# Joining the high and low relation weights: one 512-column matmul in the collecting stage

### What does this kernel compute?

```
h = relu(layernorm(x));  x = x + attention(h, src, dst)          # 8 heads, softmax over the edges of a node
h = relu(layernorm(x))                                           # 12500 x 256
gate = sigmoid(h[src] . gate_weight[type])                       # 16 relations
msg  = (h[src] @ weight[type]) * edge_weight * gate              # weight: 16 x 256 x 256
x    = x + relu(segment_sum(msg, dst))
```

### What was edited?

The two weight tiles become one, `w_both`, in which the 256 high and the 256 low columns of a relation and half lie next to each other. `transform` issues one matmul of 512 columns for high sums x both weights, into all 512 columns of the bank, and one of 256 columns for low sums x high weights into columns 0 to 255: 2 matmuls in place of 3. The columns 256 to 511 then hold high sums x low weights, and have to be added: ScalarE's `take_small` copies them into `product` (where it copied the whole product before) and counts up the new semaphore `small_got`; VectorE's new `take_product`, after `places` and before `prepare`, waits for it, adds columns 0 to 255 and counts up `product_got`. The writers of the weights and the general path only change their slices.

```diff
-        w_hi = keep("w_hi", [P, C, R, D], F32R)
-        w_lo = keep("w_lo", [P, C, R, D], F32R)
+        w_both = keep("w_both", [P, C, R, 2, D], F32R)
...
-                nc.vector.tensor_tensor(w_lo[:, :, rels, :], staged[part % 2][:, :, :, :],
-                                        w_hi[:, :, rels, :].bitcast(F32), ALU.subtract).then_inc(w_lo_got, 1)
+                nc.vector.tensor_tensor(w_both[:, :, rels, 1, :], staged[part % 2][:, :, :, :],
+                                        w_both[:, :, rels, 0, :].bitcast(F32), ALU.subtract).then_inc(w_lo_got, 1)
...
-                nc.scalar.copy(w_hi[:, :, part_rels[part], :], staged[part % 2][:, :, :, :]).then_inc(w_hi_got, 1)
+                nc.scalar.copy(w_both[:, :, part_rels[part], 0, :], staged[part % 2][:, :, :, :]).then_inc(w_hi_got, 1)
...
+            def take_product(g):
+                rows = rows_in(g)
+                dve.wait_ge(small_got, g + 1)
+                nc.vector.tensor_tensor(product[0:rows, :], o_ps[g % 2][0:rows, 0:D], product[0:rows, :], ALU.add
+                                        ).then_inc(product_got, 1)
...
                 if w == 0 and 0 <= g - 2 < GROUPS:
                     places(g - 2)
+                    take_product(g - 2)
...
-            def take_product(g):
+            def take_small(g):
                 act.wait_ge(o_put, g + 1)
                 wait(act, sum_put, g)
                 rows = rows_in(g)
-                nc.scalar.copy(product[0:rows, :], o_ps[g % 2][0:rows, 0:D]).then_inc(product_got, 1)
+                nc.scalar.copy(product[0:rows, :], o_ps[g % 2][0:rows, D:2 * D]).then_inc(small_got, 1)
...
                 if w == 0 and 0 <= g - 2 < GROUPS:
-                    take_product(g - 2)
+                    take_small(g - 2)
...
-                        for n, (s, weights) in enumerate(((s_hi, w_hi), (s_hi, w_lo), (s_lo, w_hi))):
-                            last = nc.tensor.matmul(o_ps[g % 2][0:rows, 0:D], s[v][:, c, rel, 0:rows], weights[:, c, rel, :],
-                                                    start=rel == 0 and c == 0 and n == 0,
-                                                    stop=rel == R - 1 and c == C - 1 and n == 2)
+                        nc.tensor.matmul(o_ps[v][0:rows, :], s_hi[v][:, c, rel, 0:rows],
+                                         w_both[:, c, rel, :, :].rearrange("p n d -> p (n d)"),
+                                         start=rel == 0 and c == 0, stop=False)
+                        last = nc.tensor.matmul(o_ps[v][0:rows, 0:D], s_lo[v][:, c, rel, 0:rows], w_both[:, c, rel, 0, :],
+                                                start=False, stop=rel == R - 1 and c == C - 1)
```

More of the change, by code:

```diff
@@ L207, in build @@
         hidden(nc, x, agg_rows, src, dst, etype, eweight, wo, bo, wgate, wrel, x1_rows, h_rows, base_rows, ident, iota_row,
-               iota_col, eps, irregular, uneven, w_hi, w_lo, src_list, key_list, weight_list, type_list, place, low_shift,
+               iota_col, eps, irregular, uneven, w_both, src_list, key_list, weight_list, type_list, place, low_shift,
                low_base)
-        collect(nc, h_rows, x1_rows, iota_wide, w_hi, w_lo, src_list, key_list, weight_list, type_list, place, low_shift,
+        collect(nc, h_rows, x1_rows, iota_wide, w_both, src_list, key_list, weight_list, type_list, place, low_shift,
                 low_base, out)
         collect_any(nc, any_sems, h_rows, x1_rows, acc_rows, src, dst, etype, eweight, uneven, ident, iota_row, iota_col,
-                    w_hi, w_lo, out)
+                    w_both, out)
 def project(nc, sems, x, src, dst, wq, bq, wk, bk, wv, bv, hT_rows, kv_rows, run_flags, local_rows, end_rows, fault_rows,
@@ L1103, in hidden @@
 def hidden(nc, x, agg_rows, src, dst, etype, eweight, wo, bo, wgate, wrel, x1_rows, h_rows, base_rows, ident, iota_row,
-           iota_col, eps, irregular, uneven, w_hi, w_lo, src_list, key_list, weight_list, type_list, place, low_shift, low_base):
+           iota_col, eps, irregular, uneven, w_both, src_list, key_list, weight_list, type_list, place, low_shift, low_base):
     with ExitStack() as ctx:
@@ L1562, in _, with collect @@
                     list_turned(k - TURNS)
-def collect(nc, h_rows, x1_rows, iota_wide, w_hi, w_lo, src_list, key_list, weight_list, type_list, place, low_shift,
+def collect(nc, h_rows, x1_rows, iota_wide, w_both, src_list, key_list, weight_list, type_list, place, low_shift,
             low_base, out):
@@ L1609, in collect @@
         s_put, s_hi_got, s_lo_got = sem("s_put"), sem("s_hi_got"), sem("s_lo_got")
-        o_put, product_got = sem("o_put1"), sem("product_got")
+        o_put, small_got, product_got = sem("o_put1"), sem("small_got"), sem("product_got")
         place_got, sum_put, sums_got, result_got = sem("place_got"), sem("sum_put"), sem("sums_got_c"), sem("result_got")
@@ L2138, in _, with collect_any @@
             pe.nop(nofuse=True)
-def collect_any(nc, sems, h_rows, x1_rows, acc_rows, src, dst, etype, eweight, uneven, ident, iota_row, iota_col, w_hi, w_lo,
+def collect_any(nc, sems, h_rows, x1_rows, acc_rows, src, dst, etype, eweight, uneven, ident, iota_row, iota_col, w_both,
                 out):
@@ L2326, in body @@
                         for c in range(C):
-                            for n, weights in enumerate((w_hi, w_lo)):
+                            for n in range(2):
                                 last = nc.tensor.matmul(rel_ps[r % 2][:, 0:D], hcT[:, c, :],
-                                                        weights[:, c, r, :].bitcast(F32), start=c == 0 and n == 0,
+                                                        w_both[:, c, r, n, :].bitcast(F32), start=c == 0 and n == 0,
                                                         stop=c == C - 1 and n == 1)
```

### Where does the old version spend its time?

The page is one execution under the profiler, slowest core; times in us unless marked ns, Lnnn a source line. Parts: engine busy times, 40 slices in busy tenths (PEclk is TensorE's granted clock), DMA queues, the critical chain, the costliest instruction groups (busy, mean ns, idle before and its releaser), DMA issues.

```text
span 6265.5 us, 91210 instructions
## 1 busy us (share of the span) xinstructions
PE 5250.5 (84%) x30939; PEld 4587.7 (73%) x30939; DVE 4338.0 (69%) x8544; ACT 2916.6 (47%) x6143; POOL 3269.5 (52%) x3453
## 2 busy tenths in 40 slices
PE   7578778888887887767598999998999999989998
PEld 5466666666666666646588888888888888888888
DVE  7577777777777777767665666666666666666665
ACT  6455555545555555536443444443444444444443
POOL 0266666666666666622454455545555554555552
PEclk9777888787778778879899999999999999999999
DMA  7676767666676767656433333323333332333331
GB/s 237 202 217 209 217 210 217 212 212 214 210 217 209 218 209 216 213 156 197 146 88 85 85 86 86 87 82 86 86 88 85 85 88 84 88 85 86 88 87 55
DMA packets 405003, 912.06 MB, mean 146 GB/s; under 512 B 74887, under 2 KB 210536, under 8 KB 404258
## 3 DMA queue, kind: packets, MB, share of 16 engines
q0 software_dynamic: 214032, 672.86, 37.1%
q1 hardware_dynamic: 190502, 233.30, 11.5%
HBM read 806.08 MB, written 99.79 MB: 145 GB/s over the span
## 4 chain that ended last, share of the span: by engine, by line
PE 33%; another core or an unknown queue 7%; DVE 5%; issue 4%; ACT 3%; POOL 0%; DMA 0%; DVEq 0%; ACTq 0%; POOLq 0%
PE product_ps L1837 18%; PE s_ps L1824 13%; ACT hc_hi L1775 2%; DVE hc_lo L1717 2%; DVE s_lo L1725 2%; PE sum_ps_c L1848 1%; PE sum_ps_c L1852 1%; ACT s_hi L1782 1%; DVE hot L1712 1%; DVE picked L1696 0%; DVE logit L1700 0%; DVE chosen L1692 0%; ACT gate L1767 0%; DVE scale L1704 0%
## 5 line engine op out<-in xcount | busy, mean ns | idle before, releaser
L1670 POOL DMA_INDIRECT h_in<-h_rows,src_list x1661 | 1603.6, 965 | 1554.2 <-DVE hc_lo L1717 1117.1
L845 POOL DMA_INDIRECT kvg<-kv_rows,src_idx x1661 | 1579.5, 951 | 1010.6 <-issue 486.7
L1725 DVE TENSOR_TENSOR s_lo<-s_ps,s_hi 128x960 fp32r<-128x960 f32 x554 | 638.1, 1152 | 1042.6 <-ACT s_hi L1782 1003.5
L1837 PE MATMUL product_ps<-w_lo,s_hi 128*128 128x256 f32 x4448 | 1259.2, 283 | 53.9 <-issue 52.6
L1837 PE MATMUL product_ps<-w_hi,s_lo 128*128 128x256 f32 x4448 | 1257.4, 283 | 44.1 <-issue 42.0
L1837 PE MATMUL product_ps<-w_hi,s_hi 128*128 128x256 f32 x4448 | 1260.5, 283 | 40.1 <-issue 38.7
L1782 ACT CAST s_hi<-s_ps 128x960 fp32r<-128x960 f32 x554 | 533.7, 963 | 1339.4 <-remote 1179.8
L1046 PE MATMUL sum_ps<-kvg,onehot 128*128 128x264 f32 x3322 | 1038.9, 485 | 132.2 <-issue 75.3
L1046 PEld LDWEIGHTS sum_ps<-kvg,onehot 128*128 128x128 f32 x3322 | 808.3, 248 | 345.0 <-issue 160.7
L1824 PE MATMUL s_ps<-hot,hc_hi 128*128 128x480 f32 (+2 forms) x3324 | 891.2, 349 | 99.9 <-DVE hc_lo L1717 60.7
L1837 PEld LDWEIGHTS product_ps<-w_hi,s_lo 128*128 128x128 f32 x4448 | 839.9, 189 | 65.7 <-issue 64.3
(11 more groups left out here) (245 smaller groups left out, 6661.3 us busy)
## 6 DMA issues: line engine op xcount, KB each, us to landing
local_wide<-local_rows SPq DMA_DIRECT2D x119, 448.0 KB
kvg<-kv_rows,src_idx POOLq DMA_INDIRECT x1661
h_in<-h_rows,src_list POOLq DMA_INDIRECT x1661
kv_rows<-kv_two SPq DMA_DIRECT2D x48, 512.0 KB
x_in<-x_rows SPq DMA_DIRECT2D x139, 128.0 KB
out_rows<-x_in SPq DMA_DIRECT2D x139, 128.0 KB
agg_rows<-sums SPq DMA_DIRECT2D x119, 132.0 KB
hT_win<-hT_rows SPq DMA_DIRECT2D x119, 128.0 KB
```

The lines of the kernel that those rows point to most:

```text
L845: pool.indirect_dma_start(out=kv[u][:, t, 0:2 * D], out_offset=None, in_=kv_rows, in_offset=bass.IndirectOffsetOnAxis(ap=src_idx[:, i, t:t ...
L1670: pool.indirect_dma_start(out=h_in[:, q % HRING, t % 3, :], out_offset=None, in_=h_rows, in_offset=bass.IndirectOffsetOnAxis(ap=column(src ...
L1725: nc.vector.tensor_tensor(split(s_lo[v], w), built(s_ps[u]), split(s_hi[v], w).bitcast(F32), ALU.subtract).then_inc(s_lo_got, 1)
L1837: last = nc.tensor.matmul(o_ps[g % 2][0:rows, 0:D], s[v][:, c, rel, 0:rows], weights[:, c, rel, :], start=rel == 0 and c == 0 and n == 0, ...
```

### How long did it take before?

| | us |
|---|---|
| median of 3 runs (5500.15 to 5502.97) | 5501.84 |
| span of the profiled execution | 6265.5 |
| TensorE busy / weight loads | 5250.5 / 4587.7 |
| VectorE busy | 4338.0 |
| ScalarE busy | 2916.6 |
| GpSimd busy | 3269.5 |

### What did the forecast say?

TensorE was taken to bound the collecting stage, mostly through the product matmuls. Joining saves 29 us on the path, less 0.5 at the end, 28 in round figures: 5502 - 28 = 5474 us, range 5438 to 5512.

### Did it help?

Run time went down by 0.76%.

| | before, us | after, us |
|---|---|---|
| median of 4 runs each | 5501.91 (5500.15 to 5502.97) | 5461.18 (5457.74 to 5465.87) |
| ratio, with its 95% interval | 1 | 0.9924 (0.9910 to 0.9938) |

The change makes the kernel faster by 41 us (34 to 50), where 28 were forecast. The profiled execution after has a span of 5462.1 us, as long as its runs.

A forecast was written before the change was run, and what follows sets the result against it.

The forecast's parts named there:

- Step 1: Product matmuls: a joined 512-column matmul costs 0.233 us in place of 2 x 0.120, saving 31 us over 4448 pairs.
- fixed cost: Rival, product matmuls: the 13 ns above the columns is paid once per matmul, saving 59 us, 5443; chance 0.18.
- Step 2: Collecting stage: between 0.70 and nearly all of the product's 31 us saving is on the path; 29 us taken.
- Step 3: VectorE, once a group: the new add of the halves takes 0.41 us, hidden behind the first quarter's 24 product matmuls.
- Steps 4 and 5: Merge wait hidden except about 0.5 us once at the end; weights' preparation with another stride costs nothing, at most 3 us.
- that of no gain: Rival, product matmuls: time goes with columns, so a pair saves 0 to 0.0025 us, 5491 to 5502; chance 0.19.
- The slower one: Rival, first quarter of each group: VectorE's add stalls the second building step, 42 us slower, 5544; chance 0.09.

The follow-up runs named there:

- e3_grouped: Kernel after, with each quarter's eight 512-column matmuls issued first and then its eight 256-column ones: 5474.84 us, 0.9945 of before.
- e10_narrow_loads_before: Kernel before, with 64-column instead of 128-column weight loads in all product matmuls but a group's first and last: 5478.23 us, 0.9955 of before.
- second profile: Kernel before, unchanged, profiled once more: 5502.69 us, with a profiled span of 5501.1 us.
- e6_add1: Kernel after, with one further VectorE instruction (0.63 us) right before the add in each group: 5466.93 us, 0.9924 of before.
- e7_add3: Kernel after, with three further VectorE instructions (1.75 us) right before the add in each group: 5561.85 us, 1.0098 of before.
- e8_narrow_before: Kernel before, with 64 in place of 128 sums a group in both product and merge: 5532.25 us, 1.0042 of before.

### Why was the prediction right, point by point?

- *What bounds the kernel.* Right: TensorE holds 99% of the chain in both kernels, and its first row there is the product.
- *Step 1, joining.* Right: a 512-column start is followed after 233.1 ns, as in the project stage. The pair gave 33 us where 31 were predicted, since the two matmuls that are joined stood 120.3 ns apart in the mean, not 120. The term that was mis-sized stands beside it: the remaining 256-column matmul was taken as unchanged, and it gave 4 us (118.9 to 118.0 ns). The order is part of both: in `e3_grouped` the short ones lose 7 us again and the long ones 6.
- *The cause.* The prediction had no mechanism for the 7 ns, and weighed a fixed cost per matmul. `e10_narrow_loads_before` shows the load as the larger part of the gain, 24 of 41 us; the rest is open. The rule of 2.5 ns a matmul from the Trainium skill ("TensorE: Matmul & The Clock Gate", section "Back-to-back issue gap"), 11 us, came out too low: the runs show 7.4 ns a pair.
- *Step 2, the share on the path.* The upper end, 1, was right, and the reason for leaning to it in the main: the unnamed waits were of the first profile alone. The sizes held against each other there do not belong together, though: of the 764 us, 267 lay ahead of the collecting stage (its first building matmul starts at 3075.7 us in the first profile, at 2808.9 in the second), so the stage lost 497, not the 660 of its unnamed waits and issue.
- *The sum.* 28 us were forecast and 41 came (34 to 50). By the trace the product gave 37 where 29 stood, and building 6, which the forecast did not have; the later begin of the stage takes 4 of it back. Building was not changed, and what shortens it is not settled, so that part of the total is not the prediction's merit.
- *Step 3, the add.* Right: 405 ns (estimated 0.41), hidden; TensorE's idle time ahead of the building matmuls that wait for `hc_lo` is 32.5 us before (second profile) and 31.5 after. The room left is 0.93 us by the trace, more than the 0.42 forecast from the disturbed profile, and `e6_add1` and `e7_add3` bracket it between 0.63 and 1.75.

```profile
L1736 DVE TENSOR_TENSOR product<-product_ps,product x139: 403/405/425, 2849.9 to 5452.0; 128x256 f32<-128x256 f32 x138, 64x256 f32<-64x256 f32 x1
```

This is the add after: count, shortest, median and longest in ns, first and last start.

- *Steps 4 and 5.* The tail grew by 0.2 us (0.5 forecast). VectorE's writers of the weights kept their 2.34 us.
- *The rivals.* The interval excludes that of no gain. The fixed cost named 5443 and a spacing of 0.227; neither came, though 5461 lies between it and the forecast's 5474, and the interval (34 to 50 us saved) holds neither. The slower one needed more work before `hc_lo` than one add, and came with 1.75 us more.

### What carries over to other kernels?

Where TensorE sets the time and each matmul brings its own load, read the start spacing, not the duration, and take it from a row of the same width, format and pattern of loads; then let one load serve as many columns as the output tile has (512 here: 41 us), and try short matmuls behind long ones (13 us here). A small instruction on an engine with room is free until the room ends, and the room is read at the place where its result is next waited for. Before a chain of waits is believed, its span is held against the runs.

### What was not expected of the hardware?

- The cost of a matmul depends on its neighbour, with the same loads: up to the next product matmul, 256 columns cost 117.7 ns behind 512 in the kernel after, and in `e3_grouped` 117.6 behind 512 and 120.0 behind 256.
- One profiled execution was 764 us longer than every run, with ScalarE waiting some 9.3 us at a time for a release that the profile did not name; a second profile of the same kernel had none of it.
- The merge takes 0.97 us where its matmuls with the product have 64 rows (`e8_narrow_before`), and 0.67 where they have 128. No run tells why.
- At 0.46 ns a column (117.7 / 256, 233.1 / 512) a row of these matmuls is slower than half of the 512-column spacing at the lower clock, 0.425 / 2 / 512 = 0.415, with the clock granted at 1.00. No run here tells why.
